# Raw projections of a second attention: both banks of the first transposes copied by ScalarE, values ahead of the second transposes, merged maxima

## The chip, the cores and the metric

The kernel runs on one core of one Trainium2 chip. The metric is the device time of one execution in microseconds (us). TensorE multiplies matrices, VectorE and ScalarE work element by element and read its results out of eight PSUM banks, GpSimd helps with small steps and fills, SyncE issues transfers.

## The reference, cut to what matters

A small vision tower over 16 images of 64 patches, 192 features and 12 heads, so 1024 tokens. A first block (feed-forward, window attention, feed-forward) gives `h`. A second attention then runs on the normalised `h`, with every tensor rounded to 127 steps of one scale for the whole tensor, and a third feed-forward ends it. What matters here is the beginning of the second attention:

```python
def fake_quant(x, bits=BITS):
    qmax = float(2 ** (bits - 1) - 1)
    scale = jnp.maximum(jnp.max(jnp.abs(x)), 1e-08) / qmax
    q = jnp.clip(jnp.round(x / scale), -qmax, qmax) * scale
    return x + jax.lax.stop_gradient(q - x)
...
wq_in = fake_quant(w_in)
qkv = jnp.einsum('bsd,ed->bse', x, wq_in)
q, k, v = jnp.split(qkv, 3, axis=-1)
...
q = fake_quant(to_heads(q))
k = fake_quant(to_heads(k))
v = fake_quant(to_heads(v))
scores = jnp.einsum('bhqd,bhkd->bhqk', q, k) / jnp.sqrt(jnp.float32(Dh))
```

`x` is the normalised `h`. The scale of `q` needs the largest magnitude of the whole of `q`, and so for `k` and `v`: no score can be made before the last raw projection is done and its maximum is known.

## The kernel before, in words

The 1024 tokens lie as eight tiles of 128. Two tiles make a pair (`u`, 0 to 3), four tiles a half (`h`, 0 and 1). Each engine has its own program, written out by hand in a fixed order, and they wait for one another by semaphores. TensorE's results go through the eight banks in turn: `task_list()` gives the order of the tasks, task n writes bank n modulo 8, `begin` waits until the task eight places earlier was read, `end` counts the task as done, and `full` lets another engine wait for it. One task is one bank.

The stretch of the change begins at the end of the second feed-forward (tasks `ff2b` 0 to 3, one for each pair, L1437) and ends at the maxima of the raw projections:

- VectorE adds the residual (`second_sum`, L1093), takes mean and variance (`stats_of`, L750 and L753), GpSimd turns the variance into a factor (L397, L398), VectorE normalises into `xn` (`norm`, L759), ScalarE writes its high half in f16 (`second_input`, L495) and VectorE the low half (`low_input`, L791).
- For each half TensorE transposes into two banks (`normalised_stack`: task `aT` h 0, L1400, and `aT` h 1, L1406). ScalarE copies the first bank, 1024 elements in each partition (L616), and VectorE the second, 512 elements (`stacked_low`, L1128), both into `xt`.
- `raw_qk(h)` makes four banks of queries and keys (tasks `aq` and `ak`, two chunks of 96 features each) with three matmuls of 512 columns for each bank (L1700), `raw_v(h)` two banks of values (tasks `av`, twelve matmuls of 192 columns, L1437).
- ScalarE copies queries into `qr` (L625, buffer `yt`), keys into `kr` (L628, buffer `qt`) and values into `vr` (L633, buffer `x2`). VectorE takes the largest magnitude of each copy (`raw_maxima`, L1113, into columns of `amc`) and of `xn` (`normal_maxima`, L1132), and one maximum over the columns (L1152, L1154).
- `spread` (L1419) transposes the columns on TensorE, and `gathered` (L744) reads the largest over all partitions. The scales and the quantization follow (from L1165), then the scores (L1472) and their maxima (L1195).

GpSimd clears a buffer of the feed-forward (L423) right behind the last factor of the normalisation. `hold_clock(n)` issues n matmuls of 512 columns whose result nobody reads, into the bank of the next task; before the change it stands at other places of the program only.

Of the kernel before, what the change touches and what calls it, by code (L numbers as in the profile page):

```python
# [21 lines left out]
ALU = mybir.AluOpType  # L22
ACT = mybir.ActivationFunctionType
# [38 lines left out]
def task_list():  # L62
    def red(name):
        return [("red", name)]
# [45 lines left out]
    def raw(kind, h):  # L110
        return [(kind, h, c) for c in range(CHUNKS)]

    t += raw("aT", 0) + raw("aq", 0) + raw("ak", 0) + raw("aT", 1) + [("av", 0), ("av", 1)]
    t += raw("aq", 1) + raw("ak", 1) + [("av", 2), ("av", 3)] + red("xn") + red("qkv")
# [33 lines left out]
def build_tower(nc, x, patch_w, consts, mix, rows, cols, ff1_w, ff2_w, qkv_w, proj_w,  # L148
                w_in, w_out, w_fc, w_proj, out):
    with ExitStack() as ctx:  # L150
# [174 lines left out]
        def full(eng, *name):  # L325

            eng.wait_ge(task_done, TASK[name] + 1)
            return banks[TASK[name] % BANKS]
# [9 lines left out]
        def half(h):  # L338
            return slice(h * HALF, (h + 1) * HALF)
# [104 lines left out]
        def _(act):  # L444
# [163 lines left out]
            def second_input(u):  # L608
                act.wait_ge(s["xn_ready"], u + 1)
                high_input(xs_b, xn, u)  # L610

            for u in (0, 1):
                second_input(u)
            def normalised_stack(h):
                bank = full(act, "aT", h, 0)
                act.activation(xt[:, 1:3, half(h)], bank[:, :].bitcast(F16).rearrange("p (z t) -> p z t", z=2),  # L616
                               ACT.Copy).then_inc(s["aT0_ready"], 1)

            normalised_stack(0)
            for u in (2, 3):  # L620
                second_input(u)
            for h in range(HALVES):
                for c in range(CHUNKS):
                    bank = full(act, "aq", h, c)
                    act.activation(qr[:, c, half(h)], bank[0:CH, :], ACT.Copy).then_inc(s["araw_ready"], 1)  # L625
                for c in range(CHUNKS):
                    bank = full(act, "ak", h, c)
                    act.activation(kr[:, c, half(h)], bank[0:CH, :], ACT.Copy).then_inc(s["araw_ready"], 1)  # L628
                if h == 0:
                    normalised_stack(1)  # L630
                for u in (2 * h, 2 * h + 1):
                    bank = full(act, "av", u)
                    act.activation(vr[:, 2 * u:2 * u + 2, :],  # L633
                                   bank[:, 0:2 * D].rearrange("p (t n) -> p t n", t=2),
                                   ACT.Copy).then_inc(s["araw_ready"], 1)
# [84 lines left out]
        def _(dve):  # L720
# [368 lines left out]
            def second_sum(u):  # L1089
                a = 25 + 6 * (u // 2)  # L1090
                bank = full(dve, "ff2b", u)
                dve.wait_ge(s["x2f_ready"], u + 1)
                dve.scalar_tensor_tensor(out=duo(x3, u), in0=bank[:, 0:2 * D].rearrange("p (t n) -> p t n", t=2),  # L1093
                                         scalar=pw[:, a:a + 1], in1=duo(x1p, u), op0=ALU.mult,
                                         op1=ALU.add).then_inc(s["x3_ready"], 1)
                dve.wait_ge(s["x3_ready"], u + 1)
                stats_of(x3, u)

# [11 lines left out]
            def raw_maxima(h, between=lambda: None):  # L1110

                def largest(col, p, src):
                    return mark(dve.tensor_reduce(amc[p, col:col + 1], src, AX.X, ALU.max, apply_absolute_value=True))  # L1113

                for j, buf in enumerate((qr, kr)):
                    for c in range(CHUNKS):
                        dve.wait_ge(s["araw_ready"], 6 * h + 2 * j + c + 1)
                        largest(24 + 4 * j + 2 * h + c, slice(0, CH), buf[:, c, half(h)])
                        if (j, c) == (1, 0):
                            between()  # L1120
                for u in (2 * h, 2 * h + 1):
                    dve.wait_ge(s["araw_ready"], 6 * h + 4 + u % 2 + 1)
                    n = largest(32 + u, slice(0, 128), duo(vr, u).rearrange("p t n -> p (t n)"))
                return n

            def stacked_low(h):
                bank = full(dve, "aT", h, 1)
                dve.tensor_copy(xt[:, 0, half(h)], bank[:, 0:HALF // 2].bitcast(F16)).then_inc(s["aT1_ready"], 1)  # L1128

            def normal_maxima(col, u, n):  # L1130
                dve.wait_ge(s["xn_ready"], u + n)
                return mark(dve.tensor_reduce(amc[:, col:col + 1], xn[:, 2 * u:2 * u + 2 * n, :], AX.XY, ALU.max,  # L1132
                                              apply_absolute_value=True))
# [6 lines left out]
            normal_maxima(59, 1, 1)  # L1140
            low_input(1, 0)
            second_sum(2)
            second_sum(3)
            norm(2, DUOS, "xn_ready")
            stacked_low(0)
# [3 lines left out]
            raw_maxima(0, lambda: stacked_low(1))  # L1149

            need(normal_maxima(60, 2, 2))
            dve.tensor_reduce(amc[:, 5:6], amc[:, 58:61], AX.X, ALU.max).then_inc(s["xn_part"], 1)  # L1152
            need(raw_maxima(1))
# [208 lines left out]
        def _(pe):  # L1362
# [347 lines left out]
            normalised_stack(0)  # L1710
            raw_qk(0)
            normalised_stack(1)
            raw_v(0)
# [167 lines left out]
```

## Time and profile before

| | us |
|---|---|
| median of 3 runs | 261.82 |
| lowest and highest | 260.58, 263.41 |
| the profiled execution | 264.4 |
| its span in the trace | 262.6 |
| busy in the span: TensorE, VectorE, ScalarE, GpSimd | 207.1, 208.1, 139.3, 42.6 |

The profiled execution is one run of its own. Its span leaves out 1.8 us at its ends. Times of the trace count from the span's start. A timeline row gives start, duration, engine, line, operation, what is written from what, how often, and in brackets the idle time of the engine ahead of it with what ended it. In a timeline the durations of neighbours on one engine may overlap, so the distance from start to start is often the better price. The granted clock is TensorE's as a share of 2.4 GHz; it has two levels, 1.00 and 0.50.

### The profile page before, as it was taken

What the parts mean: (1) busy time and instruction counts of PE and PEld (TensorE: products, weight loads), DVE (VectorE), ACT (ScalarE), POOL (GpSimd) and SP (SyncE); (2) the same over time, 40 slices, a digit from 0 to 9 for tenths busy, and PEclk for the clock granted to TensorE, in tenths of its full rate; (3) what the DMA queues carried; (4) which work ended last, traced back from release to release, by engine and by line L of the source; (5) the groups of instructions that cost most, each with busy time, mean ns of one, the idle gap of its engine ahead of it and who ended that gap; (6) DMA issues with size and microseconds to landing.
All of it is one profiled execution on the core that took longest, in us unless ns stands there. A gap on an engine that the chain in (4) does not pass through costs nothing.

```text
span 262.6 us, 4465 instructions
## 1 busy us (share of the span) xinstructions
PE 207.1 (79%) x1740; PEld 135.1 (51%) x1740; DVE 208.1 (79%) x472; ACT 139.3 (53%) x205; POOL 42.6 (16%) x65
## 2 busy tenths in 40 slices
PE   7899999999999999889985954075597202998985
PEld 3897435456647996646773633022262002443864
DVE  1398999997879766689569799999997888889541
ACT  2015868171256882377332779989971314269520
POOL 6020200320110113200114000066000010254000
PEclk9999999999999999999997695569657955799999
DMA  7996203000000000000000000000000000000002
GB/s 237 403 360 171 85 0 92 0 1 2 0 0 4 2 0 2 2 0 0 2 0 4 0 0 2 0 1 1 0 2 0 2 1 0 0 0 2 30 0 92
DMA packets 4361, 9.88 MB, mean 38 GB/s; under 512 B 569, under 2 KB 2169, under 8 KB 4340
## 3 DMA queue, kind: packets, MB, share of 16 engines
q1 hardware_dynamic: 3908, 9.13, 10.3%
q10 hardware_dynamic: 432, 0.47, 0.5%
q8 instruction: 14, 0.23, 0.4%
q14 instruction: 7, 0.06, 0.1%
HBM read 8.81 MB, written 0.79 MB: 37 GB/s over the span
## 4 chain that ended last, share of the span: by engine, by line
PE 57%; DVE 27%; ACT 6%; issue 4%; DMA 2%; POOL 2%; SPq 0%; DVEq 0%; ACTq 0%
PE bank L1437 12%; PE bank L1448 11%; PE bank L1530 6%; PE bank L1427 4%; PE bank L1386 4%; PE bank L1472 3%; DVE amc L1195 3%; PE bank L1752 3%; PE bank L1583 2%; DMA x_sb<-in_x 2%; PE bank L1700 2%; PE bank L1600 2%; DVE amc L1113 2%; PE bank L1400 2%; POOL pt L432 2%
## 5 line engine op out<-in xcount | busy, mean ns | idle before, releaser
L1448 PE MATMUL bank<-xt,ff_hl 128*128 128x512 f16 x120 | 27.5, 379 | 0.8 <-issue 0.5
L1419 PE MATMUL bank<-const_sb,amc 128*128 128x128 f32 x19 | 5.0, 314 | 25.7 <-DVE amc L1323 12.5
L483 ACT ACTIVATE pt<-bank,cols_sb,pw 128x512 f32<-128x512 f32 x24 | 18.0, 773 | 9.8 <-PE bank L1448 9.7
L826 DVE SCALAR_TENSOR_TENSOR hh<-pt,pw,hh 128x512 f16<-128x512 f32 x24 | 17.0, 746 | 3.2 <-ACT hh L473 2.8
L1448 PEld LDWEIGHTS bank<-xt,ff_hl 128*128 128x128 f16 x120 | 11.3, 98 | 14.4 <-ACT xt L459 1.0
L1496 PE MATMUL bank<-wp_sb,x_sb 128*128 128x192 f32 x96 | 16.3, 328 | 1.5 <-DMA x_sb<-in_x 1.5
L1419 PEld LDWEIGHTS bank<-const_sb,amc 128*128 128x128 f32 x19 | 2.4, 140 | 29.3 <-DVE amc L1323 12.7
L1496 PEld LDWEIGHTS bank<-wp_sb,x_sb 128*128 128x128 f32 x96 | 15.7, 192 | 2.4 <-DMA wp_sb<-in_patch_w 1.8
L1530 PE MATMUL bank<-hh,ff_hl 128*96 128x512 f16 x72 | 16.1, 380 | 0.0
L1448 PE MATMUL bank<-xt,fc_hl 128*128 128x512 f16 x60 | 13.8, 380 | 1.3 <-ACT xt L464 1.3
L1386 PE MATMUL bank<-ff_hl,eye 128*128 128x512 f16 x36 | 12.6, 499 | 1.6 <-ACT hh L689 1.6
L1437 PE MATMUL bank<-pj_hl,hh 128*128 128x192 f16 x144 | 12.5, 246 | 1.2 <-DVE hh L826 1.2
L1437 PE MATMUL bank<-ff_hl,hh 128*128 128x192 f16 x144 | 12.5, 246 | 1.2 <-DVE hh L826 1.2
L1437 PEld LDWEIGHTS bank<-pj_hl,hh 128*128 128x128 f16 x144 | 11.9, 98 | 2.2 <-DVE hh L826 1.5
L1437 PEld LDWEIGHTS bank<-ff_hl,hh 128*128 128x128 f16 x144 | 11.9, 98 | 2.2 <-DVE hh L826 1.5
L397 POOL TENSOR_SCALAR var_eps<-mv 128x2 f32<-128x2 f32 x12 | 3.0, 251 | 59.1 <-DVE mv L753 59.1
L826 DVE SCALAR_TENSOR_TENSOR hh<-pt,pm,hh 128x512 f16<-128x512 f32 x12 | 9.9, 859 | 3.1 <-ACT hh L473 2.8
L495 ACT ACTIVATE vd<-xr 128x384 f16<-128x384 f32 x8 | 4.2, 523 | 15.2 <-DVE xr L759 15.2
L483 ACT ACTIVATE pt<-bank,b_col,pm 128x512 f32<-128x512 f32 x12 | 9.0, 774 | 6.1 <-PE bank L1448 6.1
L1530 PEld LDWEIGHTS bank<-hh,ff_hl 128*96 128x96 f16 x72 | 8.7, 123 | 6.7 <-issue 0.3
L1427 PE MATMUL bank<-yt,qkv_sb 96*96 96x512 f32 x24 | 11.1, 598 | 0.0
L528 ACT ACTIVATE x_sb<-x_sb 128x512 f32<-128x512 f32 x12 | 7.0, 631 | 7.6 <-DVE x_sb L953 7.6
(259 smaller groups left out, 505.8 us busy)
## 6 DMA issues: line engine op xcount, KB each, us to landing
x_sb<-in_x SPq DMA_DIRECT2D x7, 384.0 KB, 8.6
wide_in<-in_ff_w SPq DMA_DIRECT2D x1, 768.0 KB, 8.3
wide_in<-in_w_fc SPq DMA_DIRECT2D x1, 768.0 KB, 4.2
out<-xr SPq DMA_DIRECT2D x4, 192.0 KB, 2.0
wp_sb<-in_patch_w SPq DMA_DIRECT2D x2, 288.0 KB, 4.2
wide_out<-in_ff_w SPq DMA_DIRECT2D x1, 576.0 KB, 10.4
win_sb<-in_w_in SPq DMA_DIRECT2D x1, 576.0 KB, 14.3
wide_out<-in_w_proj SPq DMA_DIRECT2D x1, 576.0 KB, 3.8
```

The costliest lines, as they stand in the source:

```text
L483: act.activation(g32[:, n % PAIRS, :], bank[:, :], ACT.Gelu_apprx_tanh, bias=bias[:, m:m + 1], scale=scale).then_inc(s["g_ready"], 1)
L826: dve.scalar_tensor_tensor(out=hh[:, 1, m, half(h)], in0=g32[:, n % PAIRS, :], scalar=up, in1=hh[:, 0, m, half(h)], op0=ALU.mult, op1=ALU. ...
L1195: n = mark(dve.tensor_reduce(amc[:, 36 + k:37 + k], S[:, i:j, :], AX.XY, ALU.max, apply_absolute_value=True))
L1386: pe.matmul(banks[at[0] % BANKS][:, :], eye16[:], w2, start=True, stop=True)
L1419: ins = pe.transpose(bank[:, 128 * (j - a):128 * (j - a) + 128], amc[:, j:j + 1].to_broadcast([128, 128]), eye)
L1427: ins = pe.matmul(bank[0:width, :], w[:, c, m0:m0 + width], rhs[:, c, half(h)], start=c == 0, stop=c == CHUNKS - 1)
L1437: ins = pe.matmul(bank[:, D * i:D * i + D], lhs(2 * u + i, c), w(c), start=c == 0, stop=c == chunks - 1)
L1448: ins = pe.matmul(bank[:, :], w[:, z, c, 128 * m:128 * m + 128], xt[:, k, half(h)], start=n == 0, stop=n == len(products) - 1)
L1472: ins = pe.matmul(bank[WIN * b:WIN * b + WIN, 128 * i:128 * i + 128], q[p, c, t0:t0 + WIN], k[p, c, :, t0:t0 + WIN], start=True, stop=True)
L1496: ins = pe.matmul(bank[:, D * (t % 2):D * (t % 2) + D], x_sb[:, t, 128 * k:128 * k + 128], wp_sb[:, k, :], start=k == 0, stop=k == KP - 1)
L1530: ins = pe.matmul(bank[0:CH, :], ff2_hl[:, b, m, CH * c:CH * c + CH], hh[:, a, m, half(h)], start=n == 0, stop=n == len(by_weight) - 1)
L1752: ins = pe.transpose(bank[:, 128 * n:128 * n + 128], s16[:, i, 128 * n:128 * n + 128].bitcast(F16), eye16[:])
```

## The change

Four things are changed, all in the stretch between the second feed-forward and the scales:

1. ScalarE copies both banks of the first transposes; VectorE still copies the low bank of the second ones, now behind the maxima of the first half's queries and keys.
2. TensorE makes the values of the first half ahead of the second transposes, and issues five fillers behind the first transposes and three behind the second.
3. ScalarE's high halves of the third and fourth pair stand behind the copy of the low bank and between the copies of queries and keys, and the big copy of the second transposes between the two values.
4. VectorE takes the maximum of both chunks of queries (and keys) of a half in one instruction over 96 x 1024, makes the third pair's sum earlier, the second pair's maximum later, and orders the other maxima anew.

```diff
-    t += raw("aT", 0) + raw("aq", 0) + raw("ak", 0) + raw("aT", 1) + [("av", 0), ("av", 1)]
-    t += raw("aq", 1) + raw("ak", 1) + [("av", 2), ("av", 3)] + red("xn") + red("qkv")
+    t += raw("aT", 0) + raw("aq", 0) + raw("ak", 0) + [("av", 0), ("av", 1)]
+    t += raw("aT", 1) + raw("aq", 1) + raw("ak", 1) + [("av", 2), ("av", 3)] + red("xn") + red("qkv")
...
+            def raw_features(key, dst, h):
+                for c in range(CHUNKS):
+                    bank = full(act, key, h, c)
+                    act.activation(dst[:, c, half(h)], bank[0:CH, :], ACT.Copy).then_inc(s["araw_ready"], 1)
...
             normalised_stack(0)
-            for u in (2, 3):
-                second_input(u)
-            for h in range(HALVES):
...
+            bank = full(act, "aT", 0, 1)
+            act.activation(xt[:, 0, half(0)], bank[:, 0:HALF // 2].bitcast(F16), ACT.Copy).then_inc(s["aT1_ready"], 1)
+            second_input(2)
+            raw_features("aq", qr, 0)
+            second_input(3)
+            raw_features("ak", kr, 0)
+            raw_values(0)
+            normalised_stack(1)
+            raw_values(1)
+            raw_features("aq", qr, 1)
+            raw_features("ak", kr, 1)
+            raw_values(2)
+            raw_values(3)
...
+            def largest(col, p, src):
+                return mark(dve.tensor_reduce(amc[p, col:col + 1], src, AX.XY, ALU.max, apply_absolute_value=True))
+
+            def feature_maxima(h, j, buf):
+                dve.wait_ge(s["araw_ready"], 6 * h + 2 * j + 2)
+                largest(24 + 4 * j + h, slice(0, CH), buf[:, :, half(h)])
...
             norm(1, DUOS, "xn_ready")
-            normal_maxima(59, 1, 1)
+            second_add(2)
             low_input(1, 0)
-            second_sum(2)
+            second_stats(2)
             second_sum(3)
             norm(2, DUOS, "xn_ready")
-            stacked_low(0)
+            normal_maxima(59, 1, 1)
             norm(3, DUOS, "xn_ready")
             low_input(2, 0)
             low_input(3, 0)
-            raw_maxima(0, lambda: stacked_low(1))
-
+            feature_maxima(0, 0, qr)
+            feature_maxima(0, 1, kr)
+            bank = full(dve, "aT", 1, 1)
+            dve.tensor_copy(xt[:, 0, half(1)], bank[:, 0:HALF // 2].bitcast(F16)).then_inc(s["aT1_ready"], 1)
+            value_maxima(0)
             need(normal_maxima(60, 2, 2))
             dve.tensor_reduce(amc[:, 5:6], amc[:, 58:61], AX.X, ALU.max).then_inc(s["xn_part"], 1)
-            need(raw_maxima(1))
+            value_maxima(1)
+            feature_maxima(1, 0, qr)
+            feature_maxima(1, 1, kr)
+            value_maxima(2)
+            need(value_maxima(3))
...
             normalised_stack(0)
+            hold_clock(5)
             raw_qk(0)
+            raw_v(0)
             normalised_stack(1)
-            raw_v(0)
+            hold_clock(3)
             raw_qk(1)
             raw_v(1)
```

The line numbers of the changed kernel differ: 11 more on TensorE, 8 more for VectorE's helpers. TensorE from the first transposes to the last values, before (transposes L1400 and L1406, queries and keys L1700, values L1437):

```order
L1400 MATMUL bank<-eye,vd 128x128 x8
L1406 MATMUL bank<-eye,vd 64x128 x8
L1700 MATMUL bank<-xt,win_q 96x512 x12
L1400 MATMUL bank<-eye,vd 128x128 x8
L1406 MATMUL bank<-eye,vd 64x128 x8
L1437 MATMUL bank<-win_q,xt 128x192 x12
L1700 MATMUL bank<-xt,win_q 96x512 x12
L1437 MATMUL bank<-win_q,xt 128x192 x12
```

And now (L1411, L1417, L1711 and L1448 are the same steps, L1397 the fillers):

```order
L1411 MATMUL bank<-eye,vd 128x128 x8
L1417 MATMUL bank<-eye,vd 64x128 x8
L1397 MATMUL bank<-ff_hl,eye 128x512 x5
L1711 MATMUL bank<-xt,win_q 96x512 x12
L1448 MATMUL bank<-win_q,xt 128x192 x12
L1411 MATMUL bank<-eye,vd 128x128 x8
L1417 MATMUL bank<-eye,vd 64x128 x8
L1397 MATMUL bank<-ff_hl,eye 128x512 x3
L1711 MATMUL bank<-xt,win_q 96x512 x12
L1448 MATMUL bank<-win_q,xt 128x192 x12
```

The first twelve values moved ahead of the second transposes, and five and three fillers were added.

VectorE from the third normalisation (L759) to the maximum over the third and fourth pair of `xn` (L1132), before; L1128 are the low banks' copies:

```order
L759 TENSOR_SCALAR xr<-x,mv,rstd 128x192 x2
L1128 COPY xt<-bank 128x512
L759 TENSOR_SCALAR xr<-x,mv,rstd 128x192 x2
L791 TENSOR_TENSOR vd<-xr,vd 128x2x192 x2
L1113 TENSOR_REDUCE amc<-yt 96x1 x2
L1113 TENSOR_REDUCE amc<-qt 96x1
L1128 COPY xt<-bank 128x512
L1113 TENSOR_REDUCE amc<-qt 96x1
L1113 TENSOR_REDUCE amc<-x 128x1 x2
L1132 TENSOR_REDUCE amc<-xr 128x1
```

And now (L767 normalises, L1125 is every maximum, L1156 the one copy left):

```order
L767 TENSOR_SCALAR xr<-x,mv,rstd 128x192 x2
L1125 TENSOR_REDUCE amc<-xr 128x1
L767 TENSOR_SCALAR xr<-x,mv,rstd 128x192 x2
L799 TENSOR_TENSOR vd<-xr,vd 128x2x192 x2
L1125 TENSOR_REDUCE amc<-yt 96x1
L1125 TENSOR_REDUCE amc<-qt 96x1
L1156 COPY xt<-bank 128x512
L1125 TENSOR_REDUCE amc<-x 128x1
L1125 TENSOR_REDUCE amc<-xr 128x1
```

The first copy is gone from VectorE, a maximum stands in its place, and the second copy stands behind whole maxima of queries and keys. ScalarE in the same stretch, before:

```order
L616 ACTIVATE xt<-bank 128x2x512
L495 ACTIVATE vd<-xr 128x2x192 x2
L625 ACTIVATE yt<-bank 96x512 x2
L628 ACTIVATE qt<-bank 96x512 x2
L616 ACTIVATE xt<-bank 128x2x512
L633 ACTIVATE x<-bank 128x384 x2
```

And now (L617 and L632 copy the two banks of transposes, L623 queries and keys, L627 values):

```order
L617 ACTIVATE xt<-bank 128x2x512
L632 ACTIVATE xt<-bank 128x512
L495 ACTIVATE vd<-xr 128x2x192
L623 ACTIVATE yt<-bank 96x512 x2
L495 ACTIVATE vd<-xr 128x2x192
L623 ACTIVATE qt<-bank 96x512 x2
L627 ACTIVATE x<-bank 128x384
L617 ACTIVATE xt<-bank 128x2x512
L627 ACTIVATE x<-bank 128x384
```

ScalarE has one copy more, and its two high halves (L495) stand apart.

## Rows read from the trace of the kernel before

**Rows 1.** The page: busy time of the engines, and the granted clock in 40 slices.

```profile
PE 207.1 (79%) x1740; PEld 135.1 (51%) x1740; DVE 208.1 (79%) x472; ACT 139.3 (53%) x205; POOL 42.6 (16%) x65
...
PEclk9999999999999999999997695569657955799999
```

**Rows 2.** The chain of waits: start us, us, what.

```profile
138.89 0.62 PE bank L1400 x8
...
139.53 1.03 ACT xt L616
140.57 2.11 issue
...
152.35 3.30 DVE amc L1113 x6
...
162.22 6.83 DVE amc L1195 x7
```

**Rows 3.** The timeline of VectorE, 137 to 152 us.

```profile
137.67 0.55 DVE L1132 TENSOR_REDUCE amc<-xr 128x1 f32<-128x384 f32 x1
138.23 0.56 DVE L791 TENSOR_TENSOR vd<-xr,vd 128x384 f16<-128x384 f32 x1
138.71 0.61 DVE L1093 SCALAR_TENSOR_TENSOR x<-bank,pw,x1p 128x384 f32<-128x384 f32 x1
139.35 0.62 DVE L750 BATCH_NORM_STATS2 stats<-x 128x6 f32<-128x192 f32 x2
...
140.17 0.58 DVE L1093 SCALAR_TENSOR_TENSOR x<-bank,pw,x1p 128x384 f32<-128x384 f32 x1
...
141.61 0.64 DVE L759 TENSOR_SCALAR xr<-x,mv,rstd 128x192 f32<-128x192 f32 x2
142.16 0.42 DVE L1128 COPY xt<-bank 128x512 f16<-128x512 f16 x1
142.86 1.68 DVE L759 TENSOR_SCALAR xr<-x,mv,rstd 128x192 f32<-128x192 f32 x2 [0.28 <-POOL rstd L398]
...
150.25 1.05 DVE L1113 TENSOR_REDUCE amc<-x 128x1 f32<-128x384 f32 x2
151.22 0.94 DVE L1132 TENSOR_REDUCE amc<-xr 128x1 f32<-128x768 f32 x1
```

**Rows 4.** The timeline of TensorE, 142 to 154 us.

```profile
142.68 5.32 PE L1700 MATMUL bank<-xt,win_q 128*96 128x512 f16 x12 [2.84 <-issue]
...
150.02 2.75 PE L1700 MATMUL bank<-xt,win_q 128*96 128x512 f16 x12
152.61 1.15 PE L1437 MATMUL bank<-win_q,xt 128*128 128x192 f16 x12
```

**Rows 5.** Windows: length; busy PE, PEld, DVE, ACT, POOL; granted clock; DMA share; GB/s.

```profile
141.50:142.00 0.50, 0.00 (x0) 0.00 (x0) 0.50 (x4) 0.00 (x0) 0.22 (x1) 0.66 0.00 0
...
142.70:148.00 5.30, 5.30 (x14) 2.56 (x15) 4.52 (x7) 2.19 (x5) 1.45 (x2) 0.50 0.01 5
...
148.50:149.00 0.50, 0.50 (x12) 0.32 (x9) 0.00 (x0) 0.35 (x2) 0.00 (x0) 1.00 0.00 0
...
155.00:155.50 0.50, 0.00 (x0) 0.00 (x0) 0.50 (x2) 0.50 (x1) 0.00 (x0) 1.00 0.00 0
```

**Rows 6.** The timeline of GpSimd, 142 to 144 us.

```profile
142.12 0.71 POOL L398 TENSOR_TENSOR rstd<-var_eps,neghalf 128x2 f32<-128x2 f32 x1
142.77 1.38 POOL L423 MEMSET ff_hl<- 128x1536 f32 x1
```

**Rows 7.** The timeline of ScalarE, at 117 and at 142 us.

```profile
117.00 1.02 ACT L459 ACTIVATE xt<-bank 128x1024 f16<-128x1024 f16 x1 [0.64 <-PE bank L1400]
117.92 0.59 ACT L464 ACTIVATE xt<-bank 128x512 f16<-128x512 f16 x1
...
142.28 0.52 ACT L495 ACTIVATE vd<-xr 128x384 f16<-128x384 f32 x1 [1.72 <-DVE xr L759]
...
145.01 1.07 ACT L625 ACTIVATE yt<-bank 96x512 f32<-96x512 f32 x2
```

More of the change, by code:

```diff
@@ L617, in normalised_stack, with raw_values @@
                                ACT.Copy).then_inc(s["aT0_ready"], 1)
-            normalised_stack(0)
-            for u in (2, 3):
-                second_input(u)
-            for h in range(HALVES):
[L623 to L635, printed above, removed]
+            def raw_features(key, dst, h):
+                for c in range(CHUNKS):
+                    bank = full(act, key, h, c)
+                    act.activation(dst[:, c, half(h)], bank[0:CH, :], ACT.Copy).then_inc(s["araw_ready"], 1)
+            def raw_values(u):
+                bank = full(act, "av", u)
+                act.activation(vr[:, 2 * u:2 * u + 2, :], bank[:, 0:2 * D].rearrange("p (t n) -> p t n", t=2),
+                               ACT.Copy).then_inc(s["araw_ready"], 1)
+            normalised_stack(0)
+            bank = full(act, "aT", 0, 1)
[11 more added lines that the diff above has]
+            raw_values(3)
             table(ACT.Exp)
@@ L1087, in _, with second_add @@
             split_second(1)
-            def second_sum(u):
+            def second_add(u):
                 a = 25 + 6 * (u // 2)
@@ L1095, in second_sum, with second_stats @@
                                          op1=ALU.add).then_inc(s["x3_ready"], 1)
+            def second_stats(u):
                 dve.wait_ge(s["x3_ready"], u + 1)
                 stats_of(x3, u)
+            def second_sum(u):
+                second_add(u)
+                second_stats(u)
             split_hidden(pw[:, 21:22])
@@ L1108, in low_input, with value_maxima @@
                 split_input(xs_b, xn, u, None, "xs3_ready")
[L1110 to L1128, printed above, removed]
+            def largest(col, p, src):
[3 more added lines that the diff above has]
+                largest(24 + 4 * j + h, slice(0, CH), buf[:, :, half(h)])
+            def value_maxima(u):
+                dve.wait_ge(s["araw_ready"], 6 * (u // 2) + 4 + u % 2 + 1)
+                return largest(32 + u, slice(0, 128), duo(vr, u))
             def normal_maxima(col, u, n):
                 dve.wait_ge(s["xn_ready"], u + n)
-                return mark(dve.tensor_reduce(amc[:, col:col + 1], xn[:, 2 * u:2 * u + 2 * n, :], AX.XY, ALU.max,
-                                              apply_absolute_value=True))
+                return largest(col, slice(0, 128), xn[:, 2 * u:2 * u + 2 * n, :])
             norm(0, DUOS, "xn_ready")
```

## The prediction

> **What bounds the kernel now.** I read the page first, then the chain of waits, then each engine's timeline around the place of the change, and last the windows for the clock. The page says only that TensorE and VectorE are each busy 79% of the span, and that the granted clock is full up to about 140 us and mixed after it [rows 1]. So no one engine bounds the whole kernel, and the stretch has to be read by itself. In the chain of waits [rows 2] it is one serial path: the first transposes start at 138.89, ScalarE copies one of their banks (139.53 to 140.56), then come 2.11 us called "issue", up to twelve raw query and key matmuls that take 5.32 us (142.68 to 148.00). Behind them come the second transposes and a copy, and at the end only VectorE's maxima, whose last six end at 155.65. The scale of the quantization needs every maximum, so nothing behind it starts earlier.
>
> The "issue" is a wait. VectorE's timeline [rows 3] shows for what: the low bank's copy, 142.16 to 142.58, stands on VectorE behind a sum, statistics and a normalisation, although the transposes were complete at 139.84, 2.84 us ahead of the matmuls [rows 4]. The windows [rows 5] show what follows. TensorE had stood idle since 139.84, the granted clock fell within 141.5 to 142.0 (mean 0.66 there), and it was 0.50, that is 1.2 GHz, for the whole of 142.7 to 148.0; from 148.5 it was 1.00 (2.4 GHz). So the first twelve matmuls ran at 5.32 / 12 = 0.44 us each, and the second twelve, which begin at 150.02 with the next group at 152.61, at 2.59 / 12 = 0.216 us [rows 4].
>
> **The change, part by part.** All times are on the clock of the trace of before.
>
> *VectorE ahead of the second transposes.* The maximum behind the second normalisation (0.56 us from its start to the next) gives way to the third sum (0.64), so the split that releases the first transposes comes 0.08 us later [rows 3]. Statistics (0.82) then start at 138.79, the fourth sum (0.61) at 139.61, its statistics at 140.22, the third normalisation at 141.06 instead of 141.61, the moved maximum at 141.61 to 142.17. GpSimd gets the last statistics 0.56 earlier, so its power ends at 142.27 instead of 142.83 [rows 6], and the fourth normalisation starts at 142.30. It took 1.68 us beside GpSimd's fill of 1.38 us, which starts right behind the power; the third took 0.64. As both follow the same power, I keep the stall: the normalisation ends at 143.98. Then the splits: ScalarE's high half 144.02 to 144.54 (0.52 [rows 7]), VectorE's low half to 145.13. The second transposes may start at 145.2; this path gains 0.56.
>
> *The low bank's copy on ScalarE.* The same pair of copies stands in the stage before: the big one starts at 117.00, the small one at 117.92 and lasts 0.59 [rows 7]. Here that makes 139.61, 140.53 and an end at 141.12, and matmuls from 141.2 instead of 142.68. That is 1.5 us earlier, although the copy itself is dearer (0.59 against 0.42).
>
> *Five fillers.* They start at 139.92 and at 0.216 each take 1.08, to 141.0, so they cost nothing: the copy ends 0.12 later. They fill the idle time ahead of the fall of the clock, and I take it that the clock stays at 1.00. Then the twelve matmuls take 2.59 us and end at 143.79 instead of 148.00. If it falls all the same they take up to 5.32; those are the two bounds.
>
> *Values ahead of the second transposes.* Twelve matmuls of 192 columns take 1.15 us [rows 4], some 1.0 up to the next group: 143.79 to 144.8. The transposes are released at 145.2, so the values fill a wait. The transposes take 0.95 as the first ones (138.89 to 139.84) and end at 146.15, three fillers at 146.85.
>
> *ScalarE's queue.* The high half for the third pair runs 141.72 to 142.24, the query copies 142.2 to 143.35, the wait for the fourth pair lasts to 144.02, and behind it are queued both key copies (a pair takes 1.07 [rows 7]; they end at 145.57), one value copy to 146.0 and the big second copy, 146.03 to 147.05. Nobody on VectorE misses the keys: it is busy until 146.18.
>
> *VectorE's maxima.* Six maxima take 3.30 us; with two of 384 elements at 0.49 [rows 3] that leaves about 0.59 for one of 512. Seven maxima over the scores take 6.83, of which two are of 512, so one of 1024 costs (6.83 − 2 × 0.59) / 5 = 1.13 [rows 2]. A merged maximum saves 0.06, four of them 0.24, of which two lie on the last piece. Queries 145.05 to 146.18, keys to 147.31, then the second low copy to 147.73. This is the new wait: the copy could have run at 146.2 but stands behind the second maximum, and TensorE idles after its fillers from 146.85 to 147.8. The second twelve start at 147.8 instead of 150.02, 2.2 earlier.
>
> *To the end of the stage.* The twelve end at 150.39, values at 151.5. VectorE: value, normal and small maxima and a value (0.49, then 1.13 from the start of the normal maximum at 151.22 to that of the six, then 0.49) to 149.8, queries when their second copy ends (149.9) to 151.05, keys from 151.24 (second key copy) to 152.37, two values to 153.4. The last maximum so ends at 153.4 instead of 155.65: the sum is −2.25 us. All that follows (scales, scores, exponentials) hangs on it; ScalarE's copies end at 152.2, so it is free for the first scale. For the profiled execution that makes 264.4 − 2.25 = 262.15.
>
> The three timed runs have a median of 261.82, 2.6 below the profiled execution, and spread over 2.8 us. In some of them the clock may have fallen later in the gap or not at all; then before loses less. I take 2.1 as the gain in the middle: 261.8 − 2.1 = 259.7.
>
> **The rivals.** *A, the forecast:* the first twelve start 1.5 earlier, the clock is kept, −2.25 in the trace, 259.7.
>
> *B, the fillers don't hold the clock.* For: with them TensorE is still idle for most of a microsecond between 138.5 and 141.2, and transposes are short matmuls. Then two of the first twelve are warm and ten cold (0.43 each), and they end at 145.95; the values stand ahead of the transposes and run cold too, about 1.9 us, to 147.9; transposes to 149.2, fillers to 149.9, the second twelve at 149.95 against 150.02. The merged maxima leave −0.15: 261.7, no change.
>
> *C, the clock falls later, slower than before.* Place: the wait for the second low copy behind VectorE's two maxima. TensorE has two gaps close together there, 144.8 to 145.2 and 146.85 to 147.8. If the clock falls, the second twelve take 5.12 instead of 2.59 and the values 1.9 instead of 1.0, which before both ran warm. They end at 154.85, the last value is copied at 155.5 and its maximum read at 156.05: 0.4 above 155.65, so 262.2. It decides when the fall comes ahead of 147.8; with each matmul that is still warm 0.21 of the loss is gone, and with two of them the sign turns. For: before, an idle stretch of 2.84 us was enough. Against: these gaps are 0.4 and 0.95, and in the idle stretch ahead of the scale's transposes the window 155.0 to 155.5 still shows 1.00 [rows 5].
>
> *D, the clock was rarely lost in the timed runs of before.* For: the profiled execution is the slowest of the four. With the clock full, before's first twelve would have ended at 145.3, the transposes at 146.7 (released at 145.69, 0.56 behind the changed kernel), ScalarE's four copies and the big one at 148.2, and the last maximum at about 154.0. The gain is then 0.6, at most 1: 261.0.
>
> *E, the stall beside GpSimd goes too.* The fourth normalisation is 1.0 us longer beside the fill. If it started ahead of the fill, the splits would end at 144.1 and the key copies at about 144.6, and VectorE would reach the second low copy 1.0 earlier: gain 3.2, 258.6. Against: the fill started at 142.77, 0.09 ahead of the normalisation, and both still follow the same power. The Trainium skill, page "SBUF — State Buffer", section "SBUF: two separate sides", has a rule by which the order of the two starts would be all that decides: GpSimd and a VectorE instruction that needs the shared ports exclude each other, and the first holds them to its end. The trace agrees so far as that the normalisation ends 0.39 behind the fill's end.
>
> **How the numbers follow.** A 0.58, B 0.12, C 0.08, D 0.14, E 0.08. A change within 1% (2.6 us) is about what a measurement of this kernel can't tell from none. A's centre lies inside it at 0.8%, but its own range is some ±1.5 us, as the later falls of the clock differ from run to run; a third of A, all of E and a little luck elsewhere make faster 0.35. Slower by over 1% needs C together with unlucky later stages: 0.07. The rest, 0.58, is the same. The range reaches from below E (257.5) to C (262.3).
>
> **What would show it.** In the profile after: the first twelve start near 141.2 behind a ScalarE copy and last 2.6 to 2.8 with a granted clock of 1.00; values ahead of the second transposes; a TensorE gap of about 1 us before the second twelve; the fourth normalisation still near 1.6 us; the last value maximum ending near 153.4. A clock of 0.50 in the first twelve means B, in the second C; a first start later than 141.5 means that the copy's price or ScalarE's queue was read wrong; a last maximum before 152.6 means E.

## The result, and the profile after

The changed kernel takes 260.99 us (median of 22 runs, 259.96 to 262.39), the kernel before, timed beside it, 262.73 (22 runs, 260.42 to 264.49). The ratio is 0.9943 with a 95% interval of 0.9918 to 0.9968: faster by 0.57%, about 1.5 us; the medians differ by 1.74. The profiled execution took 262.21 us with a span of 260.3, where before they were 264.4 and 262.6.

The page of the changed kernel: busy time, and the granted clock in 40 slices. Against [rows 1] the clock now stays full for three slices more (24 nines instead of 21).

```profile
PE 207.3 (80%) x1748; PEld 134.8 (52%) x1748; DVE 207.1 (80%) x467; ACT 139.5 (54%) x206; POOL 42.6 (16%) x65
...
PEclk9999999999999999999999995569657655799999
```

TensorE's timeline, the changed kernel (start, duration, what, and in brackets the idle time ahead):

```profile
138.88 0.61 PE L1411 MATMUL bank<-eye,vd 128*128 128x128 f16 x8 [0.38 <-issue]
...
139.76 1.25 PE L1397 MATMUL bank<-ff_hl,eye 128*128 128x512 f16 x5
141.13 2.76 PE L1711 MATMUL bank<-xt,win_q 128*96 128x512 f16 x12
143.73 1.15 PE L1448 MATMUL bank<-win_q,xt 128*128 128x192 f16 x12
145.08 0.62 PE L1411 MATMUL bank<-eye,vd 128*128 128x128 f16 x8 [0.20 <-DVE vd L799]
...
145.98 0.82 PE L1397 MATMUL bank<-ff_hl,eye 128*128 128x512 f16 x3
147.71 2.76 PE L1711 MATMUL bank<-xt,win_q 128*96 128x512 f16 x12 [0.91 <-ACT xt L617]
```

The first transposes start at the same moment as before (138.88 and 138.89). Then come the five fillers, the first twelve start at 141.13 instead of 142.68 and take 2.76 instead of 5.32 us [rows 4], the values end just ahead of the second transposes, and the second twelve start at 147.71 instead of 150.02, behind 0.91 us idle.

VectorE's timeline from the third normalisation to the last small maximum:

```profile
140.94 0.64 DVE L767 TENSOR_SCALAR xr<-x,mv,rstd 128x192 f32<-128x192 f32 x2
...
142.20 1.68 DVE L767 TENSOR_SCALAR xr<-x,mv,rstd 128x192 f32<-128x192 f32 x2 [0.16 <-POOL rstd L398]
143.80 1.23 DVE L799 TENSOR_TENSOR vd<-xr,vd 128x384 f16<-128x384 f32 x2
144.94 1.21 DVE L1125 TENSOR_REDUCE amc<-yt 96x1 f32<-96x1024 f32 x1
146.07 1.21 DVE L1125 TENSOR_REDUCE amc<-qt 96x1 f32<-96x1024 f32 x1
147.20 0.41 DVE L1156 COPY xt<-bank 128x512 f16<-128x512 f16 x1
...
149.84 1.22 DVE L1125 TENSOR_REDUCE amc<-yt 96x1 f32<-96x1024 f32 x1 [0.26 <-ACT yt L623]
151.13 1.22 DVE L1125 TENSOR_REDUCE amc<-qt 96x1 f32<-96x1024 f32 x1
152.27 1.00 DVE L1125 TENSOR_REDUCE amc<-x 128x1 f32<-128x384 f32 x2
153.30 0.17 DVE L1165 TENSOR_REDUCE amc<-amc 128x3 f32<-128x12 f32 x1
```

The fourth normalisation (142.20) still takes 1.68 us, as in [rows 3]. The second low copy (147.20) stands behind two maxima, and the last small maximum ends at 153.47; before, the end of the same row was 155.84. ScalarE's low copy and its second big copy:

```profile
140.44 0.59 ACT L632 ACTIVATE xt<-bank 128x512 f16<-128x512 f16 x1
...
145.74 1.02 ACT L617 ACTIVATE xt<-bank 128x1024 f16<-128x1024 f16 x1
```

GpSimd's last power and its fill, which starts ahead of the fourth normalisation again, as in [rows 6]:

```profile
141.45 0.71 POOL L398 TENSOR_TENSOR rstd<-var_eps,neghalf 128x2 f32<-128x2 f32 x1
142.10 1.38 POOL L423 MEMSET ff_hl<- 128x1536 f32 x1
```

The windows show the clock (last three figures: granted clock, DMA share, GB/s) at 1.00 through both groups of twelve, where [rows 5] had 0.50:

```profile
139.84:141.10 1.26, 1.17 (x5) 0.32 (x5) 1.19 (x6) 1.19 (x2) 0.76 (x2) 1.00 0.00 0
141.10:147.70 6.60, 5.47 (x43) 3.35 (x44) 6.32 (x11) 4.83 (x9) 2.29 (x3) 1.00 0.02 4
147.70:151.50 3.80, 3.79 (x25) 2.52 (x25) 3.42 (x6) 2.77 (x6) 0.00 (x0) 1.00 0.00 0
```

Below, "the stage" is the time from the start of the first transposes to the end of the last small maximum. It is 16.95 us in the first trace of before (138.89 to 155.84) and 14.59 in the changed kernel's (138.88 to 153.47): 2.36 us less.

### The profile page after: what moved, and what is told of

The parts are those of the page before. It is cut to its first block, busy times and chain, and to the rows that moved or that the text cites. A ratio compares the mean times of both kernels' runs of the same rounds, so it can differ in the third digit from the quotient of the medians.

```text
span 260.3 us, 4477 instructions
## 1 busy us (share of the span) xinstructions
PE 207.3 (80%) x1748; PEld 134.8 (52%) x1748; DVE 207.1 (80%) x467; ACT 139.5 (54%) x206; POOL 42.6 (16%) x65
## 4 chain that ended last, share of the span: by engine, by line
PE 55%; DVE 28%; ACT 6%; issue 4%; POOL 3%; DMA 2%; SPq 0%; DVEq 0%; ACTq 0%
PE bank L1459 11%; PE bank L1448 10%; PE bank L1541 6%; PE bank L1438 4%; PE bank L1397 4%; PE bank L1483 3%; DVE amc L1206 3%; PE bank L1765 3%; PE bank L1594 2%; DMA x_sb<-in_x 2%; PE bank L1611 2%; DVE stats L758 2%; POOL pt L432 2%; PE bank L1411 1%; PE bank L1430 1%
## 5 line engine op out<-in xcount | busy, mean ns | idle before, releaser
L1397 PE MATMUL bank<-ff_hl,eye 128*128 128x512 f16 x44 | 14.8, 480 | 1.6 <-ACT hh L697 1.6
L1448 PE MATMUL bank<-ff_hl,hh 128*128 128x192 f16 x144 | 12.5, 246 | 1.2 <-DVE hh L834 1.2
L1448 PE MATMUL bank<-pj_hl,hh 128*128 128x192 f16 x144 | 12.5, 246 | 1.2 <-DVE hh L834 1.2
L1448 PEld LDWEIGHTS bank<-ff_hl,hh 128*128 128x128 f16 x144 | 11.9, 98 | 2.2 <-DVE hh L834 1.5
L1448 PEld LDWEIGHTS bank<-pj_hl,hh 128*128 128x128 f16 x144 | 11.9, 98 | 2.2 <-DVE hh L834 1.5
L495 ACT ACTIVATE vd<-xr 128x384 f16<-128x384 f32 x8 | 4.2, 523 | 12.9 <-DVE xr L767 12.9
```

The lines of the kernel that those rows point to most:

```text
L1397: pe.matmul(banks[at[0] % BANKS][:, :], eye16[:], w2, start=True, stop=True)
L1448: ins = pe.matmul(bank[:, D * i:D * i + D], lhs(2 * u + i, c), w(c), start=c == 0, stop=c == chunks - 1)
```

## The experiments

The spans of the two profiled executions differ by 2.3 us, and the timed runs by 1.5. My theory was that the saving depends on when TensorE's clock falls in before; the rivals were that the order of the work is the whole saving, and that the fall is the same in every execution. Each comparison below is with runs of before on the same chip.

**Before, a second and a third time.** No edit.

> The kernel before, unchanged, to see another profiled execution of it. Theory (the saving depends on the moment at which TensorE's clock falls in the long gap before the first twelve query and key matmuls): the fall comes at another moment than 141.7, the first twelve take something between 2.6 and 5.3 us and the last maximum ends between 154.0 and 155.7; the timed runs spread over 3 to 4 us again. Rival (the fall is tied to the idle time): it comes again 1.8 us after the last transpose, the first twelve take 5.3 us, the last maximum ends at 155.6 and the gap costs every execution the same. Ratio 1.00 either way.

> The kernel before, unchanged, for a third look at its clock. The stage is measured from the start of the first transposes to the end of the last small maximum: 16.95 us in the first trace (clock 0.50 for the first twelve), 15.61 in the second (it fell later), 15.02 with fillers that kept it. Theory: again between 15.0 and 17.0, by where the fall of the clock lies against the gap. Rival: one of the two lengths seen, nothing between.

TensorE's two groups of twelve in the second execution of before, and the windows around the first group:

```profile
142.99 4.27 PE L1700 MATMUL bank<-xt,win_q 128*96 128x512 f16 x12 [2.84 <-issue]
...
148.99 2.75 PE L1700 MATMUL bank<-xt,win_q 128*96 128x512 f16 x12
```

```profile
139.00:143.00 4.00, 0.96 (x17) 0.75 (x17) 3.76 (x14) 1.43 (x2) 1.75 (x4) 0.96 0.00 0
143.00:144.00 1.00, 1.00 (x3) 0.55 (x4) 0.83 (x1) 0.12 (x1) 1.00 (x2) 0.50 0.09 25
144.00:147.30 3.30, 3.30 (x15) 1.67 (x14) 3.10 (x7) 2.09 (x4) 0.46 (x1) 0.69 0.00 0
```

The gap ahead of the twelve is the same 2.84 us, but the clock fell later against it: the mean of 0.96 over 139 to 143 puts the fall at about 142.7, 3.5 us behind the start of the first transposes, where the first trace [rows 5] has it at 2.8. And the mean of 0.69 over the last window puts its return at about 146, ahead of the transposes. (A window's mean clock gives the share of the window at 1.00, and so the moment of the fall.) So the first twelve took 4.27 and the stage was 15.61. In the third execution the twelve took 4.30 and the stage was 15.63. The rival "the same every time" is out: one code, two costs of the same gap. The second and third are nearly equal, so two lengths are seen, not a spread, and three traces can't tell more. The 12 timed runs of this unchanged kernel gave a ratio of 0.9967 (0.9940 to 0.9995) against its own twin: a few tenths of a per cent in one such comparison say nothing.

**Fillers alone, twice.**

```diff
             normalised_stack(0)
+            hold_clock(12)
             raw_qk(0)
```

> The kernel before with one edit: twelve fillers (2.6 us at full clock) behind the first transposes, in the gap of 2.84 us. Nothing else moves, the low copy stays on VectorE. Theory (the clock is most of the saving where it falls): the clock stays at 1.00, the first twelve start at 142.7 and take 2.6, the second twelve start near 148.3 instead of 150.0, the last maximum ends near 154.0 (1.65 below 155.65), and the runs are 0.8 to 1.6 us faster than before with less spread, ratio 0.994 to 0.997. Rival (the order of the work is the saving): the fillers bring less than 0.4 us, ratio 0.9985 or more.

> The kernel before with twelve fillers in the gap alone, a second time: its trace showed a stage of 15.02 (before: 15.6 to 16.95), its timed runs nothing. Theory (the stage's saving is real but small against the scatter of the rest): stage 15.0 again, ratio 0.995 to 0.999. Rival (the fillers cost elsewhere what they save): the rest behind the stage is longer than 105.1 to 106.9, or the ratio is 1.000 or more again.

```profile
141.75 2.76 PE L1386 MATMUL bank<-ff_hl,eye 128*128 128x512 f16 x12
144.66 2.76 PE L1700 MATMUL bank<-xt,win_q 128*96 128x512 f16 x12
...
149.98 2.79 PE L1700 MATMUL bank<-xt,win_q 128*96 128x512 f16 x12 [0.19 <-ACT xt L616]
```

The clock held, the first twelve took 2.76, and the stage was 15.02 in both executions: this part of the theory stands, with 0.6 us less than the second and third trace of before and 1.9 less than the first. Order and copies of the changed kernel are worth the other 0.43 us (15.02 to 14.59). The expected gain in the timed runs did not show: ratios 0.9990 (0.9958 to 1.0023) and 0.9978 (0.9942 to 1.0014). The rest behind the stage took 105.46 and 106.04, inside the 105.1 to 106.9 of the other executions, so no cost elsewhere shows either. Whether the fillers alone help stays open at this resolution.

**The copy alone.** ScalarE also copies the low bank of the first transposes, VectorE no more; no fillers, nothing else moved.

```diff
             normalised_stack(0)
+            bank = full(act, "aT", 0, 1)
+            act.activation(xt[:, 0, half(0)], bank[:, 0:HALF // 2].bitcast(F16), ACT.Copy).then_inc(s["aT1_ready"], 1)
...
             norm(2, DUOS, "xn_ready")
-            stacked_low(0)
             norm(3, DUOS, "xn_ready")
```

> The kernel before with one edit: ScalarE copies the low bank of the first transposes too, no fillers, all other orders as before. The gap ahead of the first twelve shrinks from 2.84 to 1.3 us. Theory (the shorter gap keeps the clock without fillers, and the path then goes by the fourth normalisation and the second transposes): clock 1.00, stage 14.9 to 15.1 us, as with the twelve fillers alone; of the changed kernel's 14.6 the other 0.4 are the statistics moved earlier (0.56 us), the merged maxima and the new wait. Rival (the 1.5 us earlier start carries through): stage 13.5 to 14.0.

```profile
141.17 2.76 PE L1701 MATMUL bank<-xt,win_q 128*96 128x512 f16 x12 [1.30 <-ACT xt L616]
145.77 0.62 PE L1401 MATMUL bank<-eye,vd 128*128 128x128 f16 x8 [1.84 <-DVE vd L793]
...
148.02 4.10 PE L1701 MATMUL bank<-xt,win_q 128*96 128x512 f16 x12
```

```profile
144.00:145.50 1.50, 0.00 (x0) 0.00 (x0) 1.38 (x4) 0.90 (x2) 0.17 (x1) 1.00 0.00 0
...
148.00:149.00 1.00, 1.00 (x5) 0.54 (x4) 1.00 (x3) 0.74 (x2) 0.00 (x0) 0.50 0.00 0
```

The first twelve start 2.26 us after the transposes and run at full clock without a filler. But TensorE then idles 1.84 us ahead of the second transposes, which still wait for the fourth pair, and behind that gap the clock fell (1.00 in the first window, 0.50 in the second): the second twelve took 4.10. The stage was 15.67 where I expected 15.0. They start 9.11 us after the first transposes, the very figure of the fillers alone, so the start that came 1.5 us earlier did not carry through: from there the path went by the fourth normalisation. So a copy that ends earlier moves the idle time, and with it the place where the clock can fall; this is one execution. Ratio 0.9969 (0.9946 to 0.9992): the timed runs don't tell it from the changed kernel.

**The changed kernel without its eight fillers, twice.**

> The changed kernel with both groups of fillers (five and three) taken out; order, copies and maxima stay. TensorE is then idle for 1.3 us before the first twelve and 1.7 us before the second twelve. Theory (the shorter gap alone does not bring the clock down): times as with fillers, last maximum near 153.4, ratio to before 0.994. Rival (fillers are needed): the clock falls in one of the two gaps, the twelve behind it take up to 5.3, the last maximum ends 1.5 to 2.5 later, and the ratio is 0.998 to 1.003.

> The changed kernel without its eight fillers, a second time. In the first look the clock held through gaps of 1.3 and 1.66 us. Theory (the fillers are an insurance only): stage 14.6 again, time within 0.2% of the changed kernel on this chip. Rival (as with the copy alone, where the clock fell behind a gap of 1.84 us and the second twelve took 4.1): in this execution it falls, the second twelve take 3.5 to 5.3, the stage is 15.4 to 17.

TensorE idled 1.30 us ahead of the first twelve and 1.66 us ahead of the second, the clock stayed at 1.00 in both executions, and the stage was 14.60 and 14.59, the same as with fillers. The ratios, 0.9968 (0.9928 to 1.0009) and 0.9980 (0.9944 to 1.0017), lie above those of the changed kernel (0.9943, and 0.9967 further down), but the intervals overlap. In these traces the fillers bring nothing in the stage; that they insure other executions was not shown.

**Transposes ahead of the values again**, on TensorE and in ScalarE's copies.

```diff
             raw_qk(0)
+            normalised_stack(1)
             raw_v(0)
-            normalised_stack(1)
```

> The changed kernel with the second transposes ahead of the values again, on TensorE and in ScalarE's copies. Theory (the values only fill a wait, and the second low copy on VectorE decides the start of the second twelve): stage 14.6 as in the changed kernel, at most 0.1 more. Rival (the values' order is worth their length): 1.0 longer, 15.6.

The stage is 14.59, the second twelve start 8.83 us after the first transposes: to the hundredth the changed kernel. The values' place brings nothing by itself; TensorE idles 1.19 us ahead of the transposes instead. Ratio 0.9947 (0.9918 to 0.9976). The profiled execution as a whole was 264.21, 2.0 more than that of the changed kernel, and all of this lies ahead of the stage (first transposes at 141.14).

**GpSimd's fill held back.**

```diff
             pool.wait_ge(task_done, TASK[("ff1b", 1, FM - 1)] + 1)
+            pool.wait_ge(s["xn_part"], 1)
             pool.memset(ff1_hl[:].bitcast(F32), 0.0).then_inc(s["vdi_zero"], 1)
```

> The changed kernel with GpSimd's fill (1.38 us) held back until the maximum of the normalised input is done, so that it lies beside maxima instead of the fourth normalisation. Theory (the fill blocks the normalisation, 1.0 of its 1.68 us): the fourth normalisation takes 0.66, everything behind it up to the second twelve comes 1.0 earlier, the last maximum ends near 152.3, the fill still takes 1.4 and delays no maximum; 1.0 us faster than the changed kernel, ratio to before 0.990 to 0.991. Rival (the normalisation is long for another reason): it stays at 1.68 and nothing moves, ratio 0.994. Second rival: the path moves over to TensorE or ScalarE and under 0.4 us is left.

VectorE's fourth normalisation and the two low halves:

```profile
142.30 0.67 DVE L768 TENSOR_SCALAR xr<-x,mv,rstd 128x192 f32<-128x192 f32 x2
142.89 0.55 DVE L800 TENSOR_TENSOR vd<-xr,vd 128x384 f16<-128x384 f32 x1
143.79 0.56 DVE L800 TENSOR_TENSOR vd<-xr,vd 128x384 f16<-128x384 f32 x1 [0.35 <-ACT vd L496]
```

The normalisation takes 0.67 instead of 1.68: the fill had blocked it. The Trainium skill, page "SBUF — State Buffer", section "SBUF: two separate sides", says that GpSimd and a VectorE instruction that needs the ports shared with it exclude each other, and that the one which starts first holds them for its whole length. The trace agrees, with 1.0 us, and with a fill that starts 0.10 us ahead of the normalisation in the changed kernel. Of the 1.0 us 0.79 reached the end of the stage (13.80, where I expected all of it). The rest went in the wait of 0.35 us in the last row: ScalarE's high half of the fourth pair stands behind both query copies. Ratio 0.9929 (0.9900 to 0.9957).

**The second low copy between the maxima.**

```diff
             feature_maxima(0, 0, qr)
-            feature_maxima(0, 1, kr)
             bank = full(dve, "aT", 1, 1)
             dve.tensor_copy(xt[:, 0, half(1)], bank[:, 0:HALF // 2].bitcast(F16)).then_inc(s["aT1_ready"], 1)
+            feature_maxima(0, 1, kr)
```

> The changed kernel with the second low copy on VectorE between the maxima of queries and of keys instead of behind both. Theory (TensorE's 0.91 us idle ahead of the second twelve is this copy's place): the copy runs right behind the queries' maximum, the second twelve start when ScalarE's big copy ends, 0.9 earlier, and the stage is 14.0 (0.6 shorter, since VectorE's own row of maxima takes over as the bound). Rival (VectorE's sum of work is the bound already): the second twelve start earlier but the stage stays at 14.5 or more.

```profile
146.50 0.82 PE L1397 MATMUL bank<-ff_hl,eye 128*128 128x512 f16 x3
147.34 2.79 PE L1711 MATMUL bank<-xt,win_q 128*96 128x512 f16 x12
```

The idle time ahead of the second twelve is gone, they start 7.94 us after the first transposes (8.83 before this edit), and the stage is 14.10, nearly as expected: of 0.9 us 0.5 is left, as VectorE's maxima take over. Ratio 0.9915 (0.9882 to 0.9948), from seven timed runs.

**Both, with the order that fits them.** The fill held back and the copy between the maxima, transposes ahead of the values, no second fillers, and on ScalarE:

```diff
-            raw_features("aq", qr, 0)
-            second_input(3)
+            raw_features("aq", qr, 0, lambda c: second_input(3) if c else None)
             raw_features("ak", kr, 0)
-            raw_values(0)
             normalised_stack(1)
+            raw_values(0)
             raw_values(1)
```

> A better version by the findings: the changed kernel with GpSimd's fill held back, the second transposes ahead of the values, the second low copy on VectorE between the maxima of queries and keys, ScalarE's high half of the fourth pair between the two query copies and its big second copy ahead of the values, five fillers in the first gap and none in the second. Theory (what is left is VectorE's own row of work): the second twelve start 7.2 us after the first transposes instead of 8.8, the stage is 13.0 (14.6 in the changed kernel, 13.8 with the fill held back), VectorE waits for nothing in it but the power and the high half; ratio to before 0.987 to 0.991. Rival (ScalarE's copies take over): VectorE waits for copies of keys or queries, and the stage stays at 13.6 or more.

TensorE, then VectorE:

```profile
139.08 0.61 PE L1412 MATMUL bank<-eye,vd 128*128 128x128 f16 x8 [0.38 <-issue]
...
145.17 1.16 PE L1449 MATMUL bank<-win_q,xt 128*128 128x192 f16 x12
146.17 2.75 PE L1712 MATMUL bank<-xt,win_q 128*96 128x512 f16 x12
```

```profile
142.40 0.67 DVE L768 TENSOR_SCALAR xr<-x,mv,rstd 128x192 f32<-128x192 f32 x2
...
145.28 0.42 DVE L1156 COPY xt<-bank 128x512 f16<-128x512 f16 x1
...
151.99 0.17 DVE L1166 TENSOR_REDUCE amc<-amc 128x3 f32<-128x12 f32 x1
```

The second twelve start 7.09 us after the first transposes, with no idle time ahead, and the stage is 13.08. From 142.40 VectorE has no idle time in it. The median is 259.38 us against 261.94 of before, ratio 0.9906 (0.9870 to 0.9942): this beats before. It beats the changed kernel too: 10 of its 12 runs lie below the fastest of 12 runs of that kernel on the same chip (260.24).

**The changed kernel a second time.**

> The changed kernel, unchanged, beside the others on one chip. Theory: the stage is 14.6 again, since nothing in it depends on the moment of the clock's fall; ratio to before 0.992 to 0.997. Rival: its stage varies as that of before does (15.6 to 16.95), by more than 0.3.

Stage 14.60: in two executions it does not vary as that of before does. Ratio 0.9967 (0.9924 to 1.0009), so on this chip the gain is smaller, and its interval reaches to no gain at all. The profiled execution took 264.1 all the same, and again the excess over the first lies ahead of the stage. The first trace of before and this one, 54 matmuls of the patch projection:

```profile
7.69 9.01 PE L1496 MATMUL bank<-wp_sb,x_sb 128*128 128x192 f32 x54 [1.53 <-DMA x_sb<-in_x]
```

```profile
7.86 10.69 PE L1507 MATMUL bank<-wp_sb,x_sb 128*128 128x192 f32 x54 [1.75 <-DMA x_sb<-in_x]
```

Here they took 1.7 us more, at a mean granted clock of 0.83 between 7 and 17 us, against 1.00.

Behind the stage the clock makes a difference too. `hold_clock(7)`, seven fillers ahead of the output projection that stand in both kernels, in the first and the second trace of before:

```profile
199.83 3.17 PE L1386 MATMUL bank<-ff_hl,eye 128*128 128x512 f16 x7 [1.62 <-ACT hh L689]
```

```profile
198.53 1.68 PE L1386 MATMUL bank<-ff_hl,eye 128*128 128x512 f16 x7 [1.62 <-ACT hh L689]
```

The same gap of 1.62 us stands ahead of them, but in the first the granted clock was 0.50 through the seven (199.8 to 202.7) and in the second 1.00. The fillers are themselves in the way of the projection behind them: of their extra 1.5 us, 1.1 is left at the next transposes of maxima, which start 6.48 and 5.36 us behind the fillers' start (206.31 and 203.89). All executions together (times in us, worked out from the timelines and spans; the last column is the length of these seven fillers):

```
execution                first transposes at   stage   rest of the span   seven fillers
before, 1st              138.89                16.95   106.77             3.17
before, 2nd              139.20                15.61   105.39             1.68
before, 3rd              139.02                15.63   105.38             1.69
fillers alone            140.87 / 142.23       15.02   105.46 / 106.04    1.69 / 2.17
copy alone               138.91                15.67   106.83             3.17
changed                  138.88 / 140.72       14.59   106.87 / 106.91    3.17 / 3.17
changed, no fillers      138.69 / 138.52       14.60   105.43 / 105.47    1.69 / 1.68
transposes first         141.14                14.59   106.60             3.17
fill held back           138.99                13.80   105.42             1.68
copy between maxima      139.40                14.10   105.09             1.68
both                     139.08                13.08   105.38             1.69
```

The part ahead of the stage varies by 3.7 us (2.3 without its two latest starts) and the part behind by 1.8, with nearly the same code there. Each of these is more than the changed kernel gains in the timed runs, and it is why a difference of one profiled execution from another is no measure of this change. Every rest of 106.6 or more goes with seven fillers of 3.17 us, every one of 105.5 or less with 1.68 or 1.69. Whether the change makes the longer rest more frequent is open: both executions of the changed kernel have it and neither of those without its eight fillers, but two kernels that keep these eight (fill held back, copy between maxima) don't.

## Why the prediction was right or wrong

Forecast were 259.7 us and a gain of 0.8%; measured were 260.99 and 0.57%. The direction was right, and in the stage the mechanism too, but for the use of the fillers; the size was too large, and the chances leaned to "no change that can be told" while the many runs did tell it. The step that failed is the last one, from the trace to the median.

*VectorE ahead of the second transposes: right.* The fourth normalisation was expected at 142.30 and started at 142.20, and it kept its stall.

*The low bank's copy on ScalarE: right.* The first twelve were expected at 141.2 and started at 141.13; the copy took 0.59. But the experiment with it alone shows that this start is worth nothing by itself at the second twelve.

*Fillers: the price was right* (1.1 us in a gap, free), their use was overrated. I took it that they keep the clock. Without them it was kept too, in two executions, through gaps of 1.30 and 1.66 us: the earlier copy and the order sufficed.

*Values ahead of the transposes: right*, they fill a wait and nothing more.

*ScalarE's queue and VectorE's maxima: right to 0.1 us.* Second twelve expected at 147.8, measured 147.71; 0.95 us idle expected, 0.91 measured; end of the last values expected at 153.4, measured 153.3. The term of −2.25 us for the first trace came out as −2.36 for the stage.

*The step from the trace to the median: wrong.* "I take 2.1 as the gain in the middle" was mis-sized. The stage of before is 16.95, 15.61 and 15.63 in three executions, that of the changed kernel 14.6 in both of its own. The savings are 2.4, 1.0 and 1.0, mean 1.5. I had read one trace, the worst of the three, as nearly the middle, although rival D said what spoke against it: the profiled execution was the slowest of the four. That the timed runs show 1.5 us as well is no proof of this mean. The rest of the span has two lengths of its own, some 105.4 and 106.8; the forecast had later falls of the clock in its range, and in its centre took the rest as unchanged. From the first transposes to the end of the span (the sum of the table's two columns) before took 123.7, 121.0 and 121.0, and the changed kernel 121.5 twice. So against two of three executions of before these traces show no gain there, although the stage is 1.0 shorter. How the timed runs divide among these lengths isn't known.

*The starting point* was too low for this comparison as well: 261.82 was the median of three runs of before, and 22 runs gave 262.73. So 0.9 of the 1.3 us between the forecast time and the measured one is no matter of the change.

*The rivals.* A's mechanism with much of D's size is what happened. With the clock held by twelve fillers, the stage of before was 15.02, 1.93 less than in the first trace, where D had about 1.65; the gain over it is 0.43 us where D had 0.6. B and C did not occur in the two traces of the changed kernel, but C's mechanism did in the experiment with the copy alone: the clock fell in the second gap. E's stall was real and its size fair: 0.8 of the 1.0 us, once the fill was held back.

*The bound of 1%* for what can be told was too wide. With 22 runs on each side the interval was ±0.25%.

What is still open: how often each moment of the fall occurs in before (three traces are few), how often the seven later fillers run at the lower clock in either kernel, and whether the eight new fillers help in any execution. The order of VectorE's maxima and their merging were not undone by themselves.

## What to carry to other kernels

A wait that lets TensorE's clock fall costs twice, and the second cost depends on chance: look at several executions of the kernel before, and price the clock over all of them and over the whole span, not by one stage of the trace at hand. Fillers on the path are no insurance without a price: where the clock falls all the same, they take twice as long themselves. Where two instructions are close on the path, one early start only moves the idle time; undo the parts one by one to see which edits carry (here the copy and the order on VectorE, which were only tested together; the values' place brought nothing, and the fillers nothing in the stage). And when an instruction takes 2.5 times its sibling's time, look at what GpSimd does beside it.

## What the runs showed of the hardware

The same gap of 2.84 us brought the clock down early in one execution (0.50 through all of the twelve matmuls) and some 0.7 us later in two others. With the same gap of 1.62 us ahead of them, seven fillers ran in 1.68 or in 3.17 us. A gap of 1.84 us was once enough, with one of 1.30 some 4 us ahead of it, while gaps of 1.30 and 1.66 us in one kernel were not, twice. The patch projection at the start of the kernel took 9.0 or 10.7 us with the same code. The mean clock of 0.83 over 10 us accounts for these 1.7 us. GpSimd's fill of 1.38 us stretched a pair of normalisations from 0.67 to 1.68 us.
